# Attention values in 512-query halves, maxima reduced over two banks at once

**Profiler page.** How to read it: one execution, slowest core, us unless ns; L and a number is a source line. 1 busy time by engine, 2 the same in 40 slices (tenths; PEclk the granted TensorE clock), 3 DMA queues, 4 the chain that set the end, 5 groups by cost and what they waited for, 6 DMA issues and landing times.

```text
span 1318.7 us, 23738 instructions
## 1 busy us (share of the span) xinstructions
PE 1248.4 (95%) x8022; PEld 522.7 (40%) x8022; DVE 928.1 (70%) x1805; ACT 691.9 (52%) x1221; POOL 285.3 (22%) x211
## 2 busy tenths in 40 slices
PE   4799968999999999999999999999999999999998
PEld 1244445666666652323323433323243332342324
DVE  7698983332222268888898788887979889879812
ACT  3523321311111127776776667775657677656795
POOL 6658866534333220000001000001000000100010
PEclk9899977999999999999999999998999999999999
DMA  8713344666533210311313304203022022100010
GB/s 255 234 37 108 99 96 129 201 163 150 139 91 90 52 19 10 49 32 19 50 28 55 50 2 81 50 3 83 16 35 72 12 49 57 26 2 2 33 34 33
DMA packets 78068, 90.57 MB, mean 69 GB/s; under 512 B 14344, under 2 KB 62472, under 8 KB 77832
## 3 DMA queue, kind: packets, MB, share of 16 engines
q1 hardware_dynamic: 71816, 80.63, 25.0%
q0 software_dynamic: 6144, 8.52, 3.4%
HBM read 59.11 MB, written 29.49 MB: 67 GB/s over the span
## 4 chain that ended last, share of the span: by engine, by line
PE 75%; DVE 9%; issue 6%; POOL 6%; DMA 2%; ACT 1%; DVEq 0%; SPq 0%; POOLq 0%; ACTq 0%
PE PS L1293 21%; PE PS L1200 19%; PE PS L1318 16%; PE PS L1266 8%; POOL acc L600 3%; PE PS L1217 2%; PE PS L1249 2%; DVE qkbuf L852 1%; DMA arena<-table,idx 1%; DVE qkbuf L849 1%; PE PS L1208 1%; POOL arena L560 1%; PE PS L1177 1%; PE PS L1112 1%; DVE stat L761 1%
## 5 line engine op out<-in xcount | busy, mean ns | idle before, releaser
L730 ACT ACTIVATE expP<-PS 128x512 f32<-128x512 f32 x1024 | 555.4, 595 | 262.4 <-PE PS L1318 261.9
L960 DVE TENSOR_REDUCE marks<-PS 128x1 f32<-128x512 f32 x960 | 626.2, 688 | 75.1 <-PE PS L1200 73.9
L1293 PE MATMUL PS<-expP,Vg 128*17 128x256 f32 x4096 | 321.2, 386 | 0.1
L1200 PE MATMUL PS<-arena 96*128 96x512 bf16 x512 | 190.8, 384 | 0.0
L1200 PE MATMUL PS<-qkbuf 96*128 96x512 bf16 x448 | 169.2, 386 | 5.2 <-issue 2.9
L1318 PE MATMUL PS<-qkbuf 99*128 99x512 bf16 x512 | 153.8, 381 | 0.0
L1318 PE MATMUL PS<-arena 99*128 99x512 bf16 x512 | 153.4, 380 | 0.0
L1293 PEld LDWEIGHTS PS<-expP,Vg 128*17 128x17 f32 x4096 | 68.2, 95 | 209.5 <-issue 204.7
L698 ACT ACTIVATE arena<-PS,arena 128x512 f32<-128x512 f32 x64 | 43.9, 687 | 194.5 <-PE PS L1249 194.5
L551 POOL COPY Vg<-V 128x544 f32 (+1 forms) x16 | 10.8, 713 | 521.1 <-PE PS L1293 521.1
L1249 PE MATMUL PS<-arena,expP 128*128 128x512 f32 x256 | 119.2, 592 | 1.9 <-DVE arena L994 1.7
(11 more groups left out here) (137 smaller groups left out, 1013.9 us busy)
## 6 DMA issues: line engine op xcount, KB each, us to landing
expP<-fc SPq DMA_DIRECT2D x16, 1024.0 KB, 7.6
qk<-arena SPq DMA_DIRECT2D x96, 128.0 KB, 2.3
qkbuf<-qk SPq DMA_DIRECT2D x112, 64.0 KB
arena<-qk SPq DMA_DIRECT2D x112, 64.0 KB
qkbuf<-x SPq DMA_DIRECT2D x8, 512.0 KB, 4.8
acc<-arena SPq DMA_DIRECT2D x8, 512.0 KB, 3.6
table<-arena SPq DMA_DIRECT2D x8, 512.0 KB, 4.0
arena<-acc SPq DMA_DIRECT2D x4, 1024.0 KB, 9.9
```

Of the source, the lines that this page charges most:

```text
L730: nc.scalar.activation(expP[:, kt % 2, j, half * 512:(half + 1) * 512], PS[:, score_bank(g, st, half), :], ACT.Exp, scale=SCALE).then_inc( ...
L960: nc.vector.tensor_reduce(hmax[:, which, u[1]:u[1] + 1], PS[:, bank, :], AX.X, ALU.max).then_inc(s["side_done"], 1)
L1200: ins = mm(PS[:, bank, :], q[:, j, qt * P:(qt + 1) * P], k[:, j, half * 512:(half + 1) * 512], start=True, stop=True)
L1293: ins = mm(PS[LO * j:LO * j + VW, 4 + half, q0:q0 + 256], Vg[:, g % 2, kt, j, :], expP[:, kt % 2, j, quarter * 256:(quarter + 1) * 256], s ...
```

**Timings so far.**

- median of 3 runs: 1322.63 us (1321.36 to 1324.11)
- profiled execution: time, span: 1320.56 us, 1318.7 us
- mean granted TensorE clock: 0.975 of full speed
- busy: TensorE, weight loads, VectorE, ScalarE, GpSimd: 1248.4, 522.7, 928.1, 691.9, 285.3 us
- 600 to 700 us: TensorE, VectorE, ScalarE busy in 100 us: 100.00, 89.19, 71.28 us
- chain that ended last: TensorE, VectorE, issue, GpSimd: 75%, 9%, 6%, 6%

**Computes.**

```python
def attention(xn):
    query = heads(ct_q @ Wu_q_w + Wu_q_b) + heads(rope(ct_q @ Wq_r_w + Wq_r_b))
    key = heads(ct_kv @ Wu_k_w + Wu_k_b) + heads(rope(xn @ Wk_r_w + Wk_r_b))
    value = heads(ct_kv @ Wu_v_w + Wu_v_b)
    attn = softmax(einsum('bhqd,bhkd->bhqk', query, key) / scale, axis=-1)
    out = einsum('bhqk,bhkd->bhqd', attn, value)
    return out.transpose(0, 2, 1, 3).reshape(b, s, d_model) @ Wo_w + Wo_b

x = x + attention(xn) + moe(xn)
```

**Modification.** A group is now worked in two halves of 512 queries, each over all eight key tiles. After the four score tiles (512 queries, one per head) of a key tile come the values of the key tile before, in eight instructions of 512 columns (four matmuls) where there were sixteen of 256. The values need one PSUM bank (PVB) in place of two; the exponentials lie in a ring of four key tiles of one half. A side use of a maximum is two matmuls into a pair of banks and one VectorE reduction over 1024 keys, negated in the same instruction; there are two pairs, and a use waits for the reduction of the use two before it. The side uses stand before the first and the third score tile of a key tile. ScalarE copies the finished half's sums in front of the exponentials of the next half's second key tile. The batch row's base (accb) is loaded in group 2 of its own row, and the first half of a row is normalised, and in the last row also transposed and projected, before the row's attention ends. The diff, cut to its core (the waits on renamed counts elsewhere change in the same way):

```diff
-SLOTS = 3
-MAXES = 2 * G4 * QT
-AHEAD = 14
+PAIRS_KT = 1
+PAIRS_G = 2 * KT // PAIRS_KT
+PTILES = PAIRS_KT * G4
+HALF_P = PAIRS_G // 2
+SLOTS = 2 * G4 * KT // 2
+RING = 4 // PAIRS_KT
+BEFORE_TILE = (0, 2)
+MAXES = G4 * QT
+AHEAD = 7
 SCORES = (0, 1, 2)
-SIDE = (3, 7, 6)
+PVB = 3
+SIDE = (4, 6)
...
-    steps = G4 * KT
-    more = [] if last and g == NG - 1 else [("max", n, 1) for n in range(AHEAD, MAXES)]
-    late = [("neg",)] if more else []
+    seq = [] if last and g == NG - 1 else [("max", n, 1) for n in range(AHEAD, MAXES)] + [("neg",)]
     if not (last and g >= NG - 2):
-        late = [("max", 0, 2), ("max", 1, 2)] + late + [("max", n, 2) for n in range(2, AHEAD)]
-    early = [] if first and g == 0 else [("norm", 0), ("norm", 1)]
+        seq = seq[:-1] + [("max", 0, 2), ("max", 1, 2)] + seq[-1:] + [("max", n, 2) for n in range(2, AHEAD)]
+    extra = {}
+    if not (first and g == 0):
+        extra[6] = ("norm", 1)
+    extra[22] = ("norm", 0)
     if g == 0 and not first:
-        early += more[16:18] + [("turn", n) for n in range(4)]
-        seq = more[:16] + early + more[18:] + late
-    else:
-        if g == 1 and not first:
-            early += [("out", n) for n in range(4)]
-        seq = more[:16] + early + more[16:] + late
-    begin = 0 if more else 8
-    busy = steps - begin - (0 if len(late) > 1 or not more else AHEAD // 2)
-    out = [[[] for _ in range(SLOTS)] for _ in range(steps)]
-    per = len(seq) / busy
+        extra |= {9: ("turn", 0), 13: ("out", 0), 18: ("turn", 1), 26: ("out", 1)}
+    if last and g == NG - 1:
+        extra |= {25: ("turn", 0), 29: ("out", 0)}
+    out = []
+    pace = max(1.0, len(seq) / SLOTS)
     at = 0
-    for st in range(begin, steps):
-        take = min(len(seq), int(per * (st - begin + 1) + 1e-6)) - at
-        places = {0: [], 1: [2], 2: [0, 1], 3: [0, 1, 2]}[take]
-        for p in places:
-            out[st][p].append(seq[at])
-            at += 1
+    for slot in range(SLOTS):
+        upto = min(len(seq), int(pace * (slot + 1) + 1e-6))
+        out.append(([extra[slot]] if slot in extra else []) + seq[at:upto])
+        at = upto
...
-        expP = sb("expP", [P, 2, G4, S])
+        expP = sb("expP", [P, RING * PAIRS_KT, G4, CH])
...
+            def load_base(b):
+                sp.dma_start(accb, acc[bass.ds(b * S, S), :].rearrange("(t p) d -> p t d", p=P)).then_inc(s["accb_in"], 16)
             def attend_row(b, first, last):
                 for g in range(NG):
-                    if g == 0 and not first:
-                        sp.dma_start(accb, acc[bass.ds((b - 1) * S, S), :].rearrange("(t p) d -> p t d", p=P)).then_inc(s["accb_in"], 16)
-                    if g == 2 and not first:
-                        sp.wait_ge(s["side_done"], side_base(b) + before_group(2, first, last))
+                    if g == 1 and not first:
+                        sp.wait_ge(s["side_done"], side_base(b) + at_use(("out", 1), 0, first, last))
                         sp.dma_start(out[bass.ds((b - 1) * S, S), :].rearrange("(t p) d -> p t d", p=P), outs).then_inc(s["out_out"], 16)
+                    if g == 2:
+                        load_base(b)
                     if not (last and g == NG - 1):
-                        load_aug((g + 1) % NG, side_base(b) + at_neg(g, first, last))
-                    if g == 3 and not first:
-                        sp.wait_ge(s["out_out"], b * 16)
+                        load_aug((g + 1) % NG, side_base(b) + at_use(("neg",), g, first, last))
                     if not last:
-                        sp.wait_ge(s["sc_ready"], (b * NG + g + 1) * HALVES)
...
             def values_row(b, first):
                 for g in range(2 if first else 0, NG):
-                    pool.wait_ge(s["pv_ready"], (b * NG + g - 1) * KT)
+                    pool.wait_ge(s["pv_ready"], (b * NG + g - 1) * PAIRS_G)
                     copy_values(b, g)
-                    if g == 0 and not first:
-                        add_bias(b)
+                    if g == NG - 1:
+                        add_bias(b + 1)
             values_row(0, True)
             with pool.Fori(1, B) as b:
                 values_row(b, False)
-            add_bias(B)
...
-            def outputs(n, half):
-                if half == 0:
-                    act.wait_ge(s["pv_half"], n)
-                else:
-                    act.wait_ge(s["pv_ready"], n * KT)
-                nc.scalar.activation(pvs[:, half * 512:(half + 1) * 512], PS[:, 4 + half, :], ACT.Copy).then_inc(s["pv_done"], 1)
+            def outputs(number, half):
+                act.wait_ge(s["pv_ready"], (number + 1) * HALF_P)
+                nc.scalar.activation(pvs[:, half, :], PS[:, PVB, :], ACT.Copy).then_inc(s["pv_done"], 1)
             def attend_row(b, first, last):
                 for g in range(NG):
                     n = b * NG + g
-                    if first and g == 1:
-                        for c in range(2):
-                            act.wait_ge(s[f"o_out{c}"], 64 * E // 2)
-                    for st in range(G4 * KT):
-                        kt, j = divmod(st, G4)
-                        if not (first and g == 0 and kt < 2):
-                            act.wait_ge(s["pv_ready"], n * KT + kt - 1)
-                        for half in range(2):
-                            act.wait_ge(s["sc_ready"], n * HALVES + st * 2 + half + 1)
-                            nc.scalar.activation(expP[:, kt % 2, j, half * 512:(half + 1) * 512], PS[:, score_bank(g, st, half), :],
+                    for p in range(PAIRS_G):
+                        if not (first and g == 0 and p < RING):
+                            act.wait_ge(s["pv_ready"], n * PAIRS_G + p - RING + 1)
+                        for i in range(PTILES):
+                            tile = p * PTILES + i
+                            if p % HALF_P == 1 and i == 0 and not (first and g == 0 and p == 1):
+                                if first and g == 0:
+                                    for c in range(2):
+                                        act.wait_ge(s[f"o_out{c}"], 64 * E // 2)
+                                outputs(2 * n + p // HALF_P - 1, (p // HALF_P + 1) % 2)
+                            act.wait_ge(s["sc_ready"], n * TILES + tile + 1)
+                            nc.scalar.activation(expP[:, p % RING * PAIRS_KT + i // G4, i % G4, :], PS[:, score_bank(g, tile), :],
                                                  ACT.Exp, scale=SCALE).then_inc(s["exp_done"], 1)
-                        if not (first and g == 0) and st in (2, 4):
-                            outputs(n, st // 2 - 1)
             attend_row(0, True, False)
             with act.Fori(1, B - 1) as b:
                 attend_row(b, False, False)
             attend_row(B - 1, False, True)
-            for half in range(2):
-                outputs(B * NG, half)
+            outputs(2 * B * NG - 1, 1)
...
+            def max_into(which, n, bank):
+                return nc.vector.tensor_reduce(nmax[:, which, n], PS[:, bank:bank + 2, :].rearrange("p b k -> p (b k)"),
+                                               AX.X, ALU.max, negate=True)
...
-                        which = (g + u[2]) % 2
-                        nc.vector.tensor_reduce(hmax[:, which, u[1]:u[1] + 1], PS[:, bank, :], AX.X, ALU.max).then_inc(s["side_done"], 1)
-                        if u == ("max", 0, 2):
-                            negate_maxima(1 - which, count + k)
-                        elif u[1] == MAXES - 1 and seq[k + 1] == ("neg",):
-                            negate_maxima(which, count + k + 1)
+                        max_into((g + u[2]) % 2, slice(u[1], u[1] + 1), bank).then_inc(s["side_done"], 1)
...
-                        half, pg = u[1], (g - 1) % NG
+                        half = u[1]
+                        pg = g if half == 0 else (g - 1) % NG
+                        if row is None:
+                            for c in range(2):
+                                dve.wait_ge(s[f"o_out{c}"], 64 * E // 2)
...
-                        half, kb = divmod(u[1], 2)
-                        nc.vector.tensor_copy(OT[:, kb, half * 512:(half + 1) * 512], PS[:, bank, :]).then_inc(s["side_done"], 1)
+                        nc.vector.tensor_copy(OT[:, :, u[1] * 512:(u[1] + 1) * 512], PS[:, bank:bank + 2, :]).then_inc(s["side_done"], 1)
                     else:
-                        if u[1] == 0:
-                            dve.wait_ge(s["accb_done"], row)
-                        i = u[1]
-                        nc.vector.tensor_tensor(out=outs[:, 2 * i:2 * i + 2, :], in0=PS[:, bank, :].rearrange("p (t d) -> p t d", t=2),
-                                                in1=accb[:, 2 * i:2 * i + 2, :], op=ALU.add).then_inc(s["side_done"], 1)
+                        half = u[1]
+                        dve.wait_ge(s["accb_done"], row)
+                        dve.wait_ge(s["out_out"], row * 16)
```

(187 more changed lines are left out.)

8 lines of the change are left out of this document (2 added, 6 removed).

**Effect.** The kernel now needs 1.8% less time.

The changed kernel takes 1297.21 us (median, 1295.98 to 1299.22) against 1321.99 us for the kernel before: ratio 0.9824, 95% interval 0.9806 to 0.9843. It is 1.8% faster, which is clear of the noise but less than 2%: 25 us where 53 were forecast, and above the forecast range. The profiled execution took 1295.98 us, with a span of 1294.2 us and a mean granted clock of 0.981.

What follows compares the result with a forecast made beforehand. The prediction took TensorE to set the attention's pace: 15 groups x 16 x 0.22 us = 53 us saved, tail gain and stalls of about 2 us cancelling, so 1322.6 - 53 gives about 1270 us, range 1256 to 1290 us.

Steps and rivals of the forecast that it cites:

- 53 were forecast: Attention, first 15 groups: 16 pairs of steps per group, each 0.22 us shorter, save 53 us in all.
- The price of a change of shape: TensorE in attention: two old steps lose one of two column-strip entries and exits, 0.22 us, from 3.06 to 2.84 us.
- stalls beside extra uses: TensorE beside extra side uses: stalls take back as much as the shortened tail gains, perhaps 2 us.
- a gain of 2 us at the tail: End of the kernel: the shortened tail gains perhaps 2 us, which stalls beside extra uses take back.
- strongest way to be wrong: Side uses: one reduction waited out per pair, 0.27 us, cancels the gain; two give about 1340 us; slower 0.05.
- VectorE's pace: Merged maxima on VectorE: two reductions make 2.45 us and stay under TensorE's pace of 2.84 us.
- The 1.23 us of a reduction: VectorE: a merged maxima reduction takes about 1.23 us, the duration of its 1024-column operation.
- In the last group nothing is won: Last group, without maxima: ScalarE's exponentials already run back to back, 11 in 6.06 us, so no gain there.

**Why the prediction was wrong.**

The kernel became faster because TensorE changes only half as often between full 128x128 matmuls and the four column strips of the values. With the values cut into two parts set apart again, and all else as changed, it took 1338.7 us against 1297.2 us: 41.5 us hang on that one point. The change as a whole gave only 24.8 us, since everything else in it costs 16.7 us (1338.7 against 1322.0 us before). The largest part of what was lost stands at the ends of the groups: with the surplus maxima there left out, the kernel took 1279.8 us.

- **The price of a change of shape was right.** The prediction read 0.22 us per two steps from the starts of successive matmuls, and made it 3.06 to 2.84 us; measured were 2.82 to 2.88 us for a key tile, which is the work of two such steps. It is the change and not the instruction: with 256-column values side by side the kernel took 1300.7 us, and they cost 1.00 us per key tile, 512-column ones 0.99. The Trainium skill says on its page "TensorEngine Tiling (Array Packing)", under Key Properties, that a change of the tiling mode drains TensorE. The traces agree in so far as each change costs time, 0.13 us on leaving the strips (0.99 us for values that stream in 2 x 0.43) and about 0.1 us on entering them; the drain itself no row shows.
- **The step that failed: "stalls beside extra uses" were put at 2 us.** The forecast let them cancel a gain of 2 us at the tail. In the first 15 groups the key tiles above the pace lost 29.7 us more than before, 16.0 of them at the group ends. There the last key tile takes 4.2 us instead of 2.82 in 13 groups. Those groups have 33 side uses for 32 slots (two in each key tile), and two pairs of banks serve the maxima. So the last slot holds two uses: the second one takes 0.44 us for its own matmuls and waits 0.60 us for a VectorE reduction of 1.2 us, and the next group's first use waits 0.40 us more, for the use right before it. Moving the extra use behind the fourth score tile and relaxing that first wait brought the key tile to 3.45 us and the time to 1289.2 us; leaving the use out, with the first wait relaxed too, brought 2.82 to 2.88 us and 1279.8 us. The prediction had the mechanism as its strongest way to be wrong, one reduction waited out for each pair, but thought of it for all pairs, and did not count the slots. Its figures for it do not fit together either: a gain of 53 us over 240 key tiles is cancelled by 0.22 us each, not by 0.27, and at 0.27 us a wait one wait would give 1335 us and two 1400, not 1340.
- **VectorE's pace was judged rightly, its bursts were not.** The 1.23 us of a reduction, taken from another operation of the same width, was close: 1218 ns. Two of them in 2.82 us leave room on average, and with the extra use gone there is no wait for a maximum's reduction at the group ends. What stalls TensorE is a third use within one key tile: buffering is two pairs deep, so it must wait whatever the average says. Six groups behind row boundaries lost another 6.6 us, and 2.7 us of it are six waits of 0.45 us for VectorE to read the turned and the projected tiles, which the trace before does not have. The remaining key tiles lost 7.1 us. Some 3 us of it are the 0.06 us by which key tiles outside the loop are longer, where the fourth score tile seems to wait for an exponential; about as much stands in the key tiles with the normalising, which exceed the pace by 1.2 us per group where it was 0.8. No run took these apart, and their causes stay open.
- **"In the last group nothing is won" was wrong by 7.4 us.** The forecast read eleven exponentials in 6.06 us as ScalarE at its limit. They start 0.55 us apart ((6.06 - 0.60) / 10), while thirteen in 6.51 us start 0.49 us apart in the kernel with a fourth bank, so ScalarE had room. TensorE set the pace before: two scores, 0.54 us, and a quarter of the values, 0.56 us, filled a step, and two steps took 2.19 us. So the halved changes could be won here as well. They were lost because four score tiles now follow each other and have three banks: the fourth waits for the first exponential, the values stand behind it, and the key tile takes 2.44 us. With a fourth bank it takes 1.96 us, 0.23 us less than the two steps before, and the group 37.5 instead of 42.5 us. About 3.4 us of the 7.4 are the transposes and the projection of half a row that moved here from the tail, which became 2.6 us shorter.

Added up over the span: 57.6 us from the undisturbed pace, less 16.0 (group ends), 6.6 and 7.1 (other key tiles) and 7.4 (last group), and 4.1 us more from the start and the tail, make 24.6 us.

**What to carry to other kernels.**

Read the price of changing the shape of matmuls from the starts of instructions in a steady stretch against a place where the same work runs without a change; then order the work so that each shape is entered once. When work is repacked into larger pieces, count the pieces against the slots and the buffers: a surplus of one per round cost 1.4 us each time here, most of it waits for the slow engine, although that engine has time on average. The number of buffers must follow the length of the run that fills them (four score tiles in a row want four banks).

**What the runs showed of the hardware that was not expected.**

Exponentials of 128x512 that follow each other without a gap start 0.49 us apart (thirteen in 6.51 us, the last of them 0.60 us, in the kernel with a fourth score bank), while the profile of the changed kernel gives 602 ns as the mean of one; reductions of 128x1024 start about 1.13 us apart (three in 3.48 us, the last of them 1.22 us) and are listed with 1218 ns. So the listed mean of one exceeds the pace of a run of them, by 0.11 and 0.09 us here, and a bound on an engine is better taken from a row that holds several. Such a row alone does not show that the engine is at its limit: eleven exponentials in 6.06 us stand in one row of the kernel before without a gap, and they start 0.55 us apart because TensorE delivered no faster.
